# Depthwise and pointwise convolutions on eight cores: another order of the calls in a strip, and 8 KB rows for the pair sum

## The chip, the cores and the metric

One Trainium2 chip, 8 cores. Each core computes 4 of the 32 images and nothing passes between cores. The time is device microseconds of the slowest core, and lower is better.

## The reference

```python
# x: (32, 256, 64, 64) float32, NCHW
edge = relu(bn(dwconv3x3(x, edge_w), ...))            # depthwise 3x3
att  = sigmoid(relu(mean_hw(x) @ fc1_w.T) @ fc2_w.T)  # per image and channel
fused = concatenate([x * att[:, :, None, None], edge], axis=1)
out = einsum('bchw,oc->bohw', fused, fusion_w) + fusion_b
out = bn(out, bn1...)
out = dwconv3x3(out, deform_w)                        # second depthwise 3x3
out = einsum('bchw,oc->bohw', out, balance_w) + balance_b
return bn(out, bn2...) * x
```

## The kernel before

**Tiles.** Channels lie on the 128 partitions, in two chunks (c = 0, 1). An image is cut into 4 strips of 16 rows (1024 values per partition and chunk), so a core goes through 16 strips, k = 0 to 15. All is float32. x is loaded once into `xring`, multiplied in place by the result and stored from there.

**A strip's way.** (1) First depthwise convolution into PSUM (`acc1`): some taps by TensorE with diagonal weights (`conv`, line 277, for c = 0), one tap as a product by ScalarE (`side1_out`, line 470) that GpSimd adds (`add_side1`, line 791), the rest by VectorE (`conv1`, line 663), 6 taps for c = 0 and 7 for c = 1. The last tap of a chunk writes `edge`; ScalarE puts scale and relu on it (`edge_out`, line 458). (2) `w1` on TensorE (lines 330 and 344) in four quarters u = 0..3, and `mix_out` (ScalarE, line 482) after each quarter. (3) Second depthwise convolution: the centre tap begins `acc2` (`begin_acc2`, ScalarE, line 496), VectorE adds 3 taps (`conv2`, line 688), the last of which writes `y`, and the 5 others are products that ScalarE writes to four `terms` tiles of 4 KB per partition (`side_out`, line 510). (4) GpSimd sums these products: `sum_a` (line 801) is one accumulating DMA that adds two tiles to two others, `sum_c` (line 811) an accumulating DMA of one tile, `sum_d` (line 821) an add of the fifth product, which reuses a tile after `sum_a`, and `finish_y` (line 831) adds the sum to `y`. (5) `w2` on TensorE (line 388) in four quarters, and VectorE's `times_x` (line 704) after each; `store` and `load` go through SP.

**Order.** Every engine runs `step(k)` for k = 0 to 17, a list of calls written out by hand; nothing overtakes on an engine. In step k VectorE does `conv1(k + 1)`, `conv2(k - 1)` and `times_x(k - 2)`, TensorE does `w1(k)`, `w2(k - 2)` and `conv(k + 2)`. Calls whose strip or tap doesn't exist do nothing. Everything between engines is by semaphore. What waits for what around the change:

- `conv2(k - 1, c)` waits for `begin_acc2(k - 1, c)`, and from the tap below on for `mix_out(k, 0)` (c = 0) or `mix_out(k, 2)` (c = 1). `begin_acc2(k - 1, 1)` waits for the last tap of `conv2(k - 1, 0)`, since both chunks share `acc2`.
- `sum_a(k, c)` waits for four products, `side_out(k, 0..3, c)`; `sum_c` for `sum_a` to land; `side_out(k, 4, c)` for `sum_a` to land; `sum_d` for `sum_c` to land and for that fifth product; `finish_y` for all of them and for the last tap of `conv2`.
- `w2(k, 0)` waits for `finish_y` of both chunks, for chunk 1 just ahead of its last two matrix passes. `w2(k, 2)` and `w2(k, 3)` wait for `times_x(k, 0)` and `times_x(k, 1)`. A `times_x` waits for its quarter of `w2`.
- `add_side1(k + 1, c)` waits for the last tap of `conv1(k + 1, c)`; `edge_out(k + 1, c)` for `add_side1`.
- Ahead of a new image `squeeze` (TensorE) waits for `times_x(k - 2, 2)`, and `hide` and `attend` (ScalarE) for `squeeze` and `excite`.

In one step GpSimd's order is `sum_c(k-1,0)`, `finish_y(k-2,1)`, `sum_a(k-1,1)`, `add_side1(k+1,0)`, `add_side1(k+1,1)`, `sum_d(k-1,0)`, `sum_c(k-1,1)`, `sum_a(k,0)`, `sum_d(k-1,1)`, `finish_y(k-1,0)`.

Of the kernel before, what the change touches and what calls it, by code (L numbers as in the profile page):

```python
# [39 lines left out]

TERM_HOME = [0, 1, 2, 3, 1]
TERM_BUFS = 2


# [30 lines left out]
def build(nc: bass.Bass, x, params, w1_t, w2_t, fc1_t, fc2_t, out):  # L77
    f32, bf16 = mybir.dt.float32, mybir.dt.bfloat16
    ACT, ALU = mybir.ActivationFunctionType, mybir.AluOpType

    with ExitStack() as ctx:
# [345 lines left out]
        def _(act):  # L427
# [71 lines left out]
            def side_out(k, n, c):  # L499

                if not (exists(k) and n < len(side_taps(k, c))):
                    return
                act.wait_ge(mix_ready[c], 2 * k + 2)
                if n == 0 and exists(k - TERM_BUFS):
                    act.wait_ge(y_ready[c], k - TERM_BUFS + 1)
                if n == 4:
                    act.wait_ge(summed[c]["a"], named_before(k + 1, c, "a"))
                tap = side_taps(k, c)[n]
                at = tap_of(1, tap, c)
                nc.scalar.activation(in_rows(terms[:, c, k % TERM_BUFS, TERM_HOME[n], :]), mix_rows(k, c, tap),  # L510
                                     ACT.Copy, scale=prm[:, at:at + 1]).then_inc(side_ready[c], 1)
# [20 lines left out]
            def sum_middle(k, c):  # L532
                if k >= STRIPS and not last(k):
                    sum_x(k, c)

            def sum_end(k, c):
                if k >= STRIPS and last(k):
                    sum_x(k, c)

            def step(k):  # L540
                side_out(k - 1, 3, 0)
                sum_middle(k + 3, 0)
                begin_acc2(k - 1, 0)
                mix_out(k, 0)
                sum_middle(k + 3, 1)
                side_out(k - 1, 0, 1)
                mix_out(k, 1)
                side1_out(k + 1, 0)
                begin_acc1(k + 2, 0)
                side_out(k - 1, 1, 1)  # L550
                side_out(k - 1, 2, 1)
                mix_out(k, 2)
                side_out(k - 1, 4, 0)
                side_out(k - 1, 3, 1)
                side1_out(k + 1, 1)
                sum_end(k + 4, 0)
                mix_out(k, 3)
                begin_acc2(k - 1, 1)
                begin_acc1(k + 2, 1)
                edge_out(k + 1, 0)  # L560
                sum_end(k + 4, 1)
                side_out(k, 0, 0)
                side_out(k, 1, 0)
                hide(k + 1)
                edge_out(k + 1, 1)
                attend(k + 1)
                side_out(k, 2, 0)
                side_out(k - 1, 4, 1)

            edge_out(0, 0)  # L570
# [15 lines left out]
        def _(dve):  # L586
# [121 lines left out]
            def step(k):  # L708
                conv1(k + 1, 1, 0, 1)
                conv1(k + 1, 0, 0, 1)  # L710
                conv1(k + 1, 0, 1, 2)
                conv1(k + 1, 1, 1, 2)
                conv1(k + 1, 0, 2, 3)
                conv1(k + 1, 1, 2, 3)
                conv1(k + 1, 0, 3, 4)
                conv1(k + 1, 1, 3, 4)
                conv1(k + 1, 0, 4, 5)
                conv1(k + 1, 0, 5, 6)
                conv1(k + 1, 1, 4, 5)
                conv2(k - 1, 0, 0, 1)  # L720
                conv2(k - 1, 0, 1, 2)
                conv1(k + 1, 1, 5, 6)
                conv2(k - 1, 0, 2, 3)
                conv1(k + 1, 1, 6, 7)
                conv2(k - 1, 0, 3, 4)
                conv2(k - 1, 0, 4, 5)
                conv1(k + 1, 0, 6, 7)
                conv2(k - 1, 0, 5, 6)
                times_x(k - 2, 0)
                conv2(k - 1, 0, 6, 7)  # L730
                conv2(k - 1, 0, 7, 8)
                conv1(k + 1, 1, 7, 8)
                conv2(k - 1, 1, 0, 1)
                times_x(k - 2, 1)
                conv2(k - 1, 1, 1, 2)
                times_x(k - 2, 2)
                conv2(k - 1, 1, 2, 3)
                conv2(k - 1, 1, 3, 4)
                conv2(k - 1, 1, 4, 5)
                conv2(k - 1, 1, 5, 6)  # L740
                conv2(k - 1, 1, 6, 7)
                conv1(k + 1, 0, 7, 8)
                times_x(k - 2, 3)
                conv2(k - 1, 1, 7, 8)

            diagonals()
            reduce_x(3, 0)
# [22 lines left out]
        @block.gpsimd  # L770
        def _(pool):
            pool.memset(ident, 0.0).then_inc(ident_ready, 1)
            pool.memset(ones, 1.0)
            pool.wait_ge(ident_ready, 1)
            pool.affine_select(out=ident, in_=ident, compare_op=ALU.not_equal, fill=1.0, base=0,
                               pattern=[[-1, P]], channel_multiplier=1).then_inc(ident_ready, 1)
            for c in range(CHUNKS):
                pool.memset(mix[:, c, 0:PITCH + 1], 0.0)
                pool.memset(mix[:, c, 2 * PITCH:(HEIGHT + 1) * PITCH:PITCH], 0.0)
                zeroed = pool.memset(mix[:, c, (HEIGHT + 1) * PITCH:mix_size], 0.0)  # L780
            zeroed.then_inc(pads_zeroed, 1)

            def add_side1(k, c):

                if not (exists(k) and side1_taps(k, c)):
                    return
                pool.wait_ge(side1_ready[c], sides1_before(k + 1, c))
                pool.wait_ge(acc1_tap[c], taps1_before(k + 1, c))
                col = max(0, -SIDE1[1])
                strip = in_rows(edge[:, k % 2, c, :])[:, :, col:col + WIDTH - 1]  # L790
                nc.gpsimd.tensor_tensor(strip, strip, term1_rows(c), ALU.add).then_inc(side1_added[c], 1)  # L791

            def sum_a(k, c):

                if not (exists(k) and has_sum(k, c, "a")):
                    return
                count = len(side_taps(k, c))
                pairs = 2 if count >= 4 else 1
                pool.wait_ge(side_ready[c], sides_before(k, c) + 2 * pairs)
                tiles = terms[:, c, k % TERM_BUFS, :, :]  # L800
                pool.dma_start(out=tiles[:, 0:2 * pairs:2, :], in_=tiles[:, 1:2 * pairs:2, :], accum_op=ALU.add  # L801
                               ).then_inc(summed[c]["a"], 16)

            def sum_c(k, c):

                if not (exists(k) and has_sum(k, c, "c")):
                    return
                pool.wait_ge(side_ready[c], sides_before(k, c) + 3)
                pool.wait_ge(summed[c]["a"], named_before(k + 1, c, "a"))
                tiles = terms[:, c, k % TERM_BUFS, :, :]  # L810
                pool.dma_start(out=tiles[:, 0, :], in_=tiles[:, 2, :], accum_op=ALU.add  # L811
                               ).then_inc(summed[c]["c"], 16)

            def sum_d(k, c):

                if not (exists(k) and has_sum(k, c, "d")):
                    return
                pool.wait_ge(side_ready[c], sides_before(k + 1, c))
                pool.wait_ge(summed[c]["c"], named_before(k + 1, c, "c"))
                tiles = terms[:, c, k % TERM_BUFS, :, :]  # L820
                nc.gpsimd.tensor_tensor(tiles[:, 0, :], tiles[:, 0, :], tiles[:, 1, :], ALU.add  # L821
                                        ).then_inc(summed[c]["d"], 1)

            def finish_y(k, c):

                if not exists(k):
                    return
                for name in "acd":
                    pool.wait_ge(summed[c][name], named_before(k + 1, c, name))
                pool.wait_ge(acc2_tap[c], taps2_before(k + 1, c))  # L830
                nc.gpsimd.tensor_tensor(y[:, k % 2, c, :], y[:, k % 2, c, :],  # L831
                                        terms[:, c, k % TERM_BUFS, 0, :], ALU.add
                                        ).then_inc(y_ready[c], 1)

            def step(k):
                sum_c(k - 1, 0)
                finish_y(k - 2, 1)
                sum_a(k - 1, 1)
                add_side1(k + 1, 0)
                add_side1(k + 1, 1)  # L840
                sum_d(k - 1, 0)
                sum_c(k - 1, 1)
                sum_a(k, 0)
                sum_d(k - 1, 1)
                finish_y(k - 1, 0)

            for k in range(TOTAL + 2):
                step(k)
# [37 lines left out]
```

## Time and profile before

| | |
|---|---|
| three runs | 484.6, 485.41 and 485.92 us, median 485.41 |
| the profiled execution | 486.22 us, its span 484.3 us on core 5, 1.9 us around the span |
| spans of the eight cores | 477.6 to 484.3 us |
| busy share of the span | TensorE 87%, VectorE 87%, ScalarE 75%, GpSimd 56% |
| queues' share of the 16 DMA engines | accumulating DMAs 54.8%, loads and stores 20.6% |

An engine's busy share is a mean over head, middle and tail. The middle runs from the first tap behind `times_x` of strip 0 (104.34 us) to the end of `times_x` of strip 12 (426.1 us): twelve strips. The page's counts show each matrix product of 512 float32 columns as 2 rows.

### The profile page before, as it was taken

Reading aid. Unit: us, or ns where it says so; the run is one execution under the profiler, and the core shown is the slowest. Engines: PE = TensorE matmul, PEld = TensorE weight load, DVE = VectorE, ACT = ScalarE, POOL = GpSimd, SP = SyncE. Lnnn points to the kernel's source line nnn. Section 1 sums busy time; section 2 is a strip of 40 time slices with the busy share of each in tenths; the row PEclk is TensorE's granted clock in tenths of the full one; section 3 lists DMA queues with packets and bytes.
Section 4 is the critical chain, followed back from the end, with each engine's and each line's share of the span. In section 5 each row is a group of like instructions: output and inputs, shape, how many; then the busy total and the mean of one; then the engine's idle time right before and its main releaser. Section 6 shows DMA issues by size and latency. Waiting matters only on the chain.

```text
span 484.3 us, 3641 instructions; the slowest of 8 cores (477.6 to 484.3 us)
## 1 busy us (share of the span) xinstructions
PE 423.3 (87%) x1004; PEld 182.0 (38%) x1004; DVE 421.5 (87%) x397; ACT 363.0 (75%) x404; POOL 271.6 (56%) x165
## 2 busy tenths in 40 slices
PE   3959897899899979997998989899899999897456
PEld 1424342343443434443443434344343434343122
DVE  2489899999899989999699999989899999965872
ACT  1075799997988978898787979889888888884300
POOL 1000327775849575756648575776659495863710
PEclk9989998999999989999899999999999999999577
DMA  7980068788898979798887979896858888787823
GB/s 176 267 321 1 1 113 146 131 181 220 179 225 171 214 170 230 168 206 204 172 215 131 232 166 224 180 214 120 200 104 173 175 173 174 144 202 147 190 70 116
DMA packets 23044, 82.88 MB, mean 171 GB/s; under 512 B 2400, under 2 KB 2416, under 8 KB 23024
## 3 DMA queue, kind: packets, MB, share of 16 engines
q0 software_dynamic: 12768, 48.24, 54.8%
q1 hardware_dynamic: 10256, 34.41, 20.6%
q8 instruction: 8, 0.13, 0.1%
q14 instruction: 12, 0.10, 0.1%
HBM read 17.63 MB, written 16.78 MB: 71 GB/s over the span
## 4 chain that ended last, share of the span: by engine, by line
DMA 26%; DVE 24%; issue 18%; ACT 11%; PE 11%; POOL 8%; SPq 1%; POOLq 1%; ACTq 0%; DVEq 0%
DMA terms<-terms 23%; DVE ps_acc L663 15%; PE ps_prod L388 7%; ACT terms L510 7%; POOL y L831 4%; DVE ps_acc L688 4%; ACT edge L458 3%; PE ps_acc L277 3%; DMA xring<-in_x 3%; DVE xring L704 2%; DVE y L688 2%; POOL edge L791 2%; POOL terms L801 1%; DVE edge L663 1%; SPq L216 1%
## 5 line engine op out<-in xcount | busy, mean ns | idle before, releaser
L663 DVE SCALAR_TENSOR_TENSOR ps_acc<-xring,prm,ps_acc 128x1008 f32<-128x1008 f32 (+3 forms) x173 | 207.3, 1252 | 5.6 <-ACT ps_acc L447 3.4
L510 ACT ACTIVATE terms<-mix,prm 128x1024 f32<-128x1024 f32 x152 | 165.8, 1138 | 10.1 <-DMA terms<-terms 10.1
L388 PE MATMUL ps_prod<-y,w_all 128*128 128x512 f32 x256 | 129.8, 636 | 36.6 <-POOL y L831 32.7
L344 PE MATMUL ps_prod<-edge,w1e 128*128 128x512 f32 x256 | 122.0, 598 | 5.3 <-ACT edge L458 5.3
L330 PE MATMUL ps_prod<-xring,w1x_att 128*128 128x512 f32 x256 | 121.1, 597 | 0.3 <-ACT mix L482 0.3
L791 POOL TENSOR_TENSOR edge<-edge,term 128x1008 f32<-128x1008 f32 x30 | 74.3, 2725 | 52.0 <-DVE edge L663 52.0
L688 DVE SCALAR_TENSOR_TENSOR ps_acc<-mix,prm,ps_acc 128x1024 f32<-128x1024 f32 x72 | 92.5, 1284 | 5.2 <-ACT ps_acc L496 4.2
L388 PEld LDWEIGHTS ps_prod<-y,w_all 128*128 128x128 f32 x256 | 49.5, 202 | 109.2 <-issue 59.4
L831 POOL TENSOR_TENSOR y<-y,terms 128x1024 f32<-128x1024 f32 x32 | 83.3, 2602 | 12.2 <-DVE y L688 10.2
L821 POOL TENSOR_TENSOR terms<-terms 128x1024 f32<-128x1024 f32 x28 | 75.7, 2703 | 15.9 <-DMA terms<-terms 15.9
L277 PE MATMUL ps_acc<-xring,diag 128*128 128x504 f32 (+1 forms) x152 | 77.0, 629 | 8.2 <-DMA xring<-in_x 8.2
L704 DVE SCALAR_TENSOR_TENSOR xring<-ps_prod,bn,xring 128x512 f32<-128x512 f32 x64 | 47.9, 748 | 32.8 <-PE ps_prod L388 32.8
L344 PEld LDWEIGHTS ps_prod<-edge,w1e 128*128 128x128 f32 x256 | 48.3, 190 | 67.4 <-issue 58.8
L330 PEld LDWEIGHTS ps_prod<-xring,w1x_att 128*128 128x128 f32 x256 | 49.0, 192 | 63.0 <-issue 59.1
L801 POOL DMA_DIRECT2D terms<-terms x32 | 43.0, 1343 | 52.7 <-ACT terms L510 47.9
L482 ACT ACTIVATE mix<-ps_prod,bn 128x512 f32<-128x512 f32 x64 | 49.5, 773 | 27.4 <-PE ps_prod L344 24.0
L811 POOL DMA_DIRECT2D terms<-terms x30 | 27.1, 904 | 67.9 <-DMA terms<-terms 67.6
L458 ACT ACTIVATE edge<-edge,bn 128x1024 f32<-128x1024 f32 x32 | 39.4, 1233 | 27.0 <-DVE edge L663 23.5
L496 ACT ACTIVATE ps_acc<-mix,prm 128x1024 f32<-128x1024 f32 x32 | 35.5, 1109 | 23.0 <-DVE y L688 22.9
L277 PEld LDWEIGHTS ps_acc<-xring,diag 128*128 128x128 f32 x152 | 30.5, 204 | 44.8 <-issue 44.7
L663 DVE SCALAR_TENSOR_TENSOR edge<-xring,prm,ps_acc 128x1024 f32<-128x1024 f32 x32 | 40.9, 1278 | 0.6
L688 DVE SCALAR_TENSOR_TENSOR y<-mix,prm,ps_acc 128x1024 f32<-128x1024 f32 x32 | 40.8, 1275 | 0.2
(46 smaller groups left out, 115.1 us busy)
## 6 DMA issues: line engine op xcount, KB each, us to landing
terms<-terms POOLq DMA_DIRECT2D x30, 1024.0 KB, 8.3
xring<-in_x SPq DMA_DIRECT2D x32, 512.0 KB, 7.2
terms<-terms POOLq DMA_DIRECT2D x32, 512.0 KB, 4.6
out<-xring SPq DMA_DIRECT2D x30, 512.0 KB, 4.5
out<-xring SPq DMA_DIRECT2D x4, 256.0 KB, 2.0
w1x<-in_w_t SPq DMA_DIRECT2D x1, 256.0 KB, 15.1
w1e<-in_w_t SPq DMA_DIRECT2D x1, 256.0 KB, 14.2
w_all<-in_w_t SPq DMA_DIRECT2D x1, 256.0 KB, 15.2
```

The source lines that it names most:

```text
L277: mm = nc.tensor.matmul(in_rows(acc1[c][:, at:at + rows * WIDTH])[:, :, col:col + cols], diag[:, c, n, :], x_rows(k, c, half * HALF_ROWS + ...
L330: mm = nc.tensor.matmul(prod[:, u % 2, :], w1x_att[:, (k // STRIPS) % 2, cc, (u // 2) * P:(u // 2 + 1) * P], x_half(k, 2 * cc + u % 2), st ...
L344: mm = nc.tensor.matmul(prod[:, u % 2, :], w1e[:, cc, (u // 2) * P:(u // 2 + 1) * P], edge[:, k % 2, cc, half * HALF:(half + 1) * HALF], s ...
L388: mm = nc.tensor.matmul(prod[:, u % 2, :], w2_all[:, cc, o * P:(o + 1) * P], y[:, k % 2, cc, half * HALF:(half + 1) * HALF], start=(cc == ...
L458: nc.scalar.activation(strip, strip, ACT.Relu, bias=bn[:, 1, c:c + 1], scale=bn[:, 0, c:c + 1]).then_inc(edge_ready[c], 1)
L510: nc.scalar.activation(in_rows(terms[:, c, k % TERM_BUFS, TERM_HOME[n], :]), mix_rows(k, c, tap), ACT.Copy, scale=prm[:, at:at + 1]).then_ ...
L663: nc.vector.scalar_tensor_tensor(out=home, in0=x_rows(k, c, top + dy, rows, col + dx, cols), scalar=prm[:, at:at + 1], in1=acc, op0=ALU.mu ...
L688: nc.vector.scalar_tensor_tensor(out=in_rows(home), in0=mix_rows(k, c, tap), scalar=prm[:, at:at + 1], in1=in_rows(acc2[:]), op0=ALU.mult, ...
L704: nc.vector.scalar_tensor_tensor(out=x_half(k, u), in0=prod[:, u % 2, :], scalar=shift[:, 4 + o:5 + o], in1=x_half(k, u), op0=ALU.add, op1 ...
L791: nc.gpsimd.tensor_tensor(strip, strip, term1_rows(c), ALU.add).then_inc(side1_added[c], 1)
L821: nc.gpsimd.tensor_tensor(tiles[:, 0, :], tiles[:, 0, :], tiles[:, 1, :], ALU.add).then_inc(summed[c]["d"], 1)
L831: nc.gpsimd.tensor_tensor(y[:, k % 2, c, :], y[:, k % 2, c, :], terms[:, c, k % TERM_BUFS, 0, :], ALU.add).then_inc(y_ready[c], 1)
```

## The change

The order of the calls within `step` changes on ScalarE, VectorE and GpSimd; TensorE's and SP's lists stay. No operation is added or removed. The products' tiles are placed so that `sum_a` adds tiles 2 and 3 to tiles 0 and 1 (rows of 8 KB) and no longer 1 and 3 to 0 and 2 (two rows of 4 KB each).

```diff
-TERM_HOME = [0, 1, 2, 3, 1]
+TERM_HOME = [0, 2, 1, 3, 2]

 # ScalarE
             def step(k):
+                begin_acc1(k + 2, 0)
                 side_out(k - 1, 3, 0)
-                sum_middle(k + 3, 0)
                 begin_acc2(k - 1, 0)
                 mix_out(k, 0)
-                sum_middle(k + 3, 1)
                 side_out(k - 1, 0, 1)
-                mix_out(k, 1)
-                side1_out(k + 1, 0)
-                begin_acc1(k + 2, 0)
                 side_out(k - 1, 1, 1)
                 side_out(k - 1, 2, 1)
+                mix_out(k, 1)
+                sum_middle(k + 3, 0)
+                side_out(k - 1, 3, 1)
+                side1_out(k + 1, 0)
                 mix_out(k, 2)
+                sum_middle(k + 3, 1)
+                side1_out(k + 1, 1)
+                mix_out(k, 3)
+                sum_end(k + 4, 0)
+                begin_acc2(k - 1, 1)
+                sum_end(k + 4, 1)
                 side_out(k - 1, 4, 0)
-                side_out(k - 1, 3, 1)
-                side1_out(k + 1, 1)
-                sum_end(k + 4, 0)
-                mix_out(k, 3)
-                begin_acc2(k - 1, 1)
+                side_out(k, 0, 0)
                 begin_acc1(k + 2, 1)
-                edge_out(k + 1, 0)
-                sum_end(k + 4, 1)
-                side_out(k, 0, 0)
                 side_out(k, 1, 0)
                 hide(k + 1)
-                edge_out(k + 1, 1)
+                edge_out(k + 1, 0)
                 attend(k + 1)
                 side_out(k, 2, 0)
+                edge_out(k + 1, 1)
                 side_out(k - 1, 4, 1)

 # VectorE
             def step(k):
                 conv1(k + 1, 1, 0, 1)
                 conv1(k + 1, 0, 0, 1)
+                conv1(k + 1, 1, 1, 2)
                 conv1(k + 1, 0, 1, 2)
-                conv1(k + 1, 1, 1, 2)
+                conv1(k + 1, 1, 2, 3)
                 conv1(k + 1, 0, 2, 3)
-                conv1(k + 1, 1, 2, 3)
+                conv2(k - 1, 0, 0, 1)
                 conv1(k + 1, 0, 3, 4)
                 conv1(k + 1, 1, 3, 4)
                 conv1(k + 1, 0, 4, 5)
+                conv2(k - 1, 0, 1, 2)
                 conv1(k + 1, 0, 5, 6)
                 conv1(k + 1, 1, 4, 5)
-                conv2(k - 1, 0, 0, 1)
-                conv2(k - 1, 0, 1, 2)
-                conv1(k + 1, 1, 5, 6)
                 conv2(k - 1, 0, 2, 3)
-                conv1(k + 1, 1, 6, 7)
                 conv2(k - 1, 0, 3, 4)
                 conv2(k - 1, 0, 4, 5)
+                conv2(k - 1, 0, 5, 6)
                 conv1(k + 1, 0, 6, 7)
-                conv2(k - 1, 0, 5, 6)
+                conv1(k + 1, 1, 5, 6)
                 times_x(k - 2, 0)
                 conv2(k - 1, 0, 6, 7)
-                conv2(k - 1, 0, 7, 8)
-                conv1(k + 1, 1, 7, 8)
+                conv1(k + 1, 1, 6, 7)
                 conv2(k - 1, 1, 0, 1)
                 times_x(k - 2, 1)
...

 # GpSimd
-                pool.dma_start(out=tiles[:, 0:2 * pairs:2, :], in_=tiles[:, 1:2 * pairs:2, :], accum_op=ALU.add
+                pool.dma_start(out=tiles[:, 0:pairs, :], in_=tiles[:, 2:2 + pairs, :], accum_op=ALU.add
...
-                pool.dma_start(out=tiles[:, 0, :], in_=tiles[:, 2, :], accum_op=ALU.add
+                pool.dma_start(out=tiles[:, 0, :], in_=tiles[:, 1, :], accum_op=ALU.add
...
-                nc.gpsimd.tensor_tensor(tiles[:, 0, :], tiles[:, 0, :], tiles[:, 1, :], ALU.add
+                nc.gpsimd.tensor_tensor(tiles[:, 0, :], tiles[:, 0, :], tiles[:, 2, :], ALU.add
...
             def step(k):
+                sum_a(k - 1, 1)
+                finish_y(k - 2, 1)
+                add_side1(k + 1, 0)
                 sum_c(k - 1, 0)
-                finish_y(k - 2, 1)
-                sum_a(k - 1, 1)
-                add_side1(k + 1, 0)
                 add_side1(k + 1, 1)
+                sum_c(k - 1, 1)
                 sum_d(k - 1, 0)
-                sum_c(k - 1, 1)
                 sum_a(k, 0)
+                finish_y(k - 1, 0)
                 sum_d(k - 1, 1)
-                finish_y(k - 1, 0)
```

## Rows read from the trace of the kernel before

**Rows 1.** Engine busy time, granted clock and DMA share over twelve strips, core 5

```profile
104.34:426.10 321.76, 300.52 (x731) 129.95 (x730) 304.67 (x277) 275.59 (x305) 215.34 (x121) 0.98 0.83 183
```

**Rows 2.** Groups of VectorE in 104.34:426.1, busy, mean, idle and its releaser

```profile
L663 DVE SCALAR_TENSOR_TENSOR ps_acc<-xring,prm,ps_acc 128x1008 f32<-128x1008 f32 (+3 forms) x132 | 157.9, 1252 | 1.9 <-PE ps_acc L277 1.5
L688 DVE SCALAR_TENSOR_TENSOR ps_acc<-mix,prm,ps_acc 128x1024 f32<-128x1024 f32 x48 | 61.6, 1284 | 0.8 <-ACT ps_acc L496 0.2
L704 DVE SCALAR_TENSOR_TENSOR xring<-ps_prod,bn,xring 128x512 f32<-128x512 f32 x49 | 36.6, 748 | 14.5 <-PE ps_prod L388 14.5
```

**Rows 3.** GpSimd in time, one strip (start us, us, instruction, wait)

```profile
270.94 1.21 POOL L801 DMA_DIRECT2D terms<-terms  x1 [2.01 <-ACT terms L510]
...
282.76 0.90 POOL L811 DMA_DIRECT2D terms<-terms  x1 [3.39 <-DMA terms<-terms]
283.36 2.68 POOL L831 TENSOR_TENSOR y<-y,terms 128x1024 f32<-128x1024 f32 x1
285.68 1.54 POOL L801 DMA_DIRECT2D terms<-terms  x1
286.47 5.03 POOL L791 TENSOR_TENSOR edge<-edge,term 128x1008 f32<-128x1008 f32 x2
```

**Rows 4.** The chain that ended last, one piece in that strip (start us, us)

```profile
270.94 11.23 DMA terms<-terms
```

**Rows 5.** TensorE in time, the same strip

```profile
269.10 1.88 PE L330 MATMUL ps_prod<-xring,w1x_att 128*128 128x512 f32 x4
...
286.10 1.13 PE L388 MATMUL ps_prod<-y,w_all 128*128 128x512 f32 x2 [2.25 <-POOL y L831]
```

**Rows 6.** VectorE in time, the same strip

```profile
268.28 10.83 DVE L663 SCALAR_TENSOR_TENSOR ps_acc<-xring,prm,ps_acc 128x1008 f32<-128x1008 f32 x9
...
281.52 2.61 DVE L688 SCALAR_TENSOR_TENSOR ps_acc<-mix,prm,ps_acc 128x1024 f32<-128x1024 f32 x2
...
287.59 0.75 DVE L704 SCALAR_TENSOR_TENSOR xring<-ps_prod,bn,xring 128x512 f32<-128x512 f32 x1
...
294.13 0.75 DVE L704 SCALAR_TENSOR_TENSOR xring<-ps_prod,bn,xring 128x512 f32<-128x512 f32 x1 [0.50 <-PE ps_prod L388]
```

**Rows 7.** ScalarE in time, the same strip

```profile
272.74 0.78 ACT L482 ACTIVATE mix<-ps_prod,bn 128x512 f32<-128x512 f32 x1 [0.19 <-PE ps_prod L344]
...
289.43 1.24 ACT L458 ACTIVATE edge<-edge,bn 128x1024 f32<-128x1024 f32 x1 [0.54 <-POOL edge L791]
290.58 2.18 ACT L510 ACTIVATE terms<-mix,prm 128x1024 f32<-128x1024 f32 x2
...
293.80 3.22 ACT L510 ACTIVATE terms<-mix,prm 128x1024 f32<-128x1024 f32 x3
```

**Rows 8.** VectorE in time where a new image begins

```profile
240.29 0.75 DVE L704 SCALAR_TENSOR_TENSOR xring<-ps_prod,bn,xring 128x512 f32<-128x512 f32 x1 [1.45 <-PE ps_prod L388]
...
242.71 9.66 DVE L663 SCALAR_TENSOR_TENSOR ps_acc<-xring,prm,ps_acc 128x1008 f32<-128x1008 f32 x8 [0.49 <-PE ps_acc L277]
```

**Rows 9.** ScalarE in time, the same place

```profile
241.84 3.21 ACT L510 ACTIVATE terms<-mix,prm 128x1024 f32<-128x1024 f32 x3
```

**Rows 10.** Accumulating DMAs by size, median us from issue to landing

```profile
terms<-terms POOLq DMA_DIRECT2D x30, 1024.0 KB, 8.3
...
terms<-terms POOLq DMA_DIRECT2D x32, 512.0 KB, 4.6
```

**Rows 11.** DMA share and rate while one pair sum travels

```profile
270.90:282.20 11.30, 11.30 (x28) 5.05 (x27) 11.27 (x10) 9.07 (x12) 5.89 (x3) 1.00 1.00 255
```

**Rows 12.** VectorE in time at the head

```profile
74.70 2.61 DVE L688 SCALAR_TENSOR_TENSOR ps_acc<-mix,prm,ps_acc 128x1024 f32<-128x1024 f32 x2 [1.10 <-ACT ps_acc L496]
```

**Rows 13.** GpSimd in time at the tail

```profile
439.73 1.58 POOL L801 DMA_DIRECT2D terms<-terms  x1
...
454.56 2.35 POOL L831 TENSOR_TENSOR y<-y,terms 128x1024 f32<-128x1024 f32 x1 [1.77 <-issue]
```

**Rows 14.** VectorE in time at the tail

```profile
470.21 0.75 DVE L704 SCALAR_TENSOR_TENSOR xring<-ps_prod,bn,xring 128x512 f32<-128x512 f32 x1
```

More of the change, by code:

```diff
@@ L717, in step @@
                 conv1(k + 1, 0, 4, 5)
+                conv2(k - 1, 0, 1, 2)
                 conv1(k + 1, 0, 5, 6)
                 conv1(k + 1, 1, 4, 5)
-                conv2(k - 1, 0, 0, 1)
-                conv2(k - 1, 0, 1, 2)
-                conv1(k + 1, 1, 5, 6)
                 conv2(k - 1, 0, 2, 3)
-                conv1(k + 1, 1, 6, 7)
                 conv2(k - 1, 0, 3, 4)
                 conv2(k - 1, 0, 4, 5)
+                conv2(k - 1, 0, 5, 6)
                 conv1(k + 1, 0, 6, 7)
-                conv2(k - 1, 0, 5, 6)
+                conv1(k + 1, 1, 5, 6)
                 times_x(k - 2, 0)
                 conv2(k - 1, 0, 6, 7)
-                conv2(k - 1, 0, 7, 8)
-                conv1(k + 1, 1, 7, 8)
+                conv1(k + 1, 1, 6, 7)
                 conv2(k - 1, 1, 0, 1)
                 times_x(k - 2, 1)
+                conv2(k - 1, 0, 7, 8)
+                conv1(k + 1, 0, 7, 8)
                 conv2(k - 1, 1, 1, 2)
                 times_x(k - 2, 2)
+                conv1(k + 1, 1, 7, 8)
                 conv2(k - 1, 1, 2, 3)
@@ L741, in step @@
                 conv2(k - 1, 1, 6, 7)
-                conv1(k + 1, 0, 7, 8)
+                conv2(k - 1, 1, 7, 8)
                 times_x(k - 2, 3)
-                conv2(k - 1, 1, 7, 8)
             diagonals()
```

## The prediction

> **What bounds the kernel now.** I cut out the middle first, because head and tail blur the shares. Twelve strips take 321.76 us, 26.8 each, and in them VectorE is busy 304.67 us, TensorE 300.52, ScalarE 275.59, the DMA engines 0.83 of the time, 22.3 us a strip [rows 1]. Nobody is full, so the question is what VectorE waits for. Its groups by line say: 14.5 us in `times_x` for TensorE's `w2`, 1.5 us in `conv1` for TensorE's `conv`, 0.2 us for ScalarE; 16.2 us for other engines in all [rows 2].
>
> Then one strip in order of time. TensorE stands idle once, 2.25 us, in the middle of `w2(k-2,0)`, waiting for `finish_y` [rows 5]. `finish_y(k-2,1)` had nothing left to wait for; it stood in GpSimd's queue behind `sum_c(k-1,0)`, which waited 3.39 us for the pair sum of another chunk to land [rows 3]. The chain of waits shows this as a ring that closes once a strip. The pair sum travels 11.23 us [rows 4]. Behind it GpSimd goes from 282.76 to 289.4 through `sum_c`, `finish_y`, the issue of `sum_a(k-1,1)` and the first `add_side1` [rows 3], 6.7 us with 0.6 ahead of it. ScalarE's `edge_out` waits for that add at 289.43, and its queue from there to the end of `side_out(k,3,0)`, which lets the next pair sum go, takes 7.6 us to 297.02 [rows 7]. 11.2 + 0.6 + 6.7 + 7.6 is 26.1, near the 26.52 us from 268.28 to the end of the strip, 294.80 (294.13 + 0.67) [rows 6]. So the bound is VectorE's list, stretched by a ring through GpSimd and the pair sum.
>
> **The change, part by part.** I walk one steady strip in the new order, with time 0 at VectorE's first tap. Durations are starts of neighbours: nine taps last 10.83, so 1.19 a tap; `times_x` 0.67 (0.75 less the overlap); a tap that needs the result of the one directly before it 1.33 (2.61 - 1.28) [rows 6]; a product on ScalarE 1.05 (2.18 / 2) [rows 7]; an add on GpSimd 2.3 to 2.5 (5.03 / 2; 283.36 to 285.68) [rows 3]; a pass of TensorE 0.43 [rows 5].
>
> *VectorE.* 19 taps and 4 `times_x`. Three taps of the old list follow their own predecessor directly (c = 0 taps 1 and 5 of `conv1`, tap 1 of `conv2`); in the new one none does. 3 x 0.14 = 0.42 us saved a strip, 5.0 in twelve. The list alone then needs 19 x 1.19 + 4 x 0.67 = 25.3, a little less where rows are cut at an image's edge: 25.1. The taps of interest start at: `conv2(k-1,0)` tap 0 at 7.1, last of `edge` c = 0 at 13.1 (end 14.4), `y` c = 0 at 15.5 (16.7), `times_x` 0 at 17.8, last of `edge` c = 1 at 18.5 (19.8), `conv2(k-1,1)` at 19.7, `times_x` 1 at 20.9, 2 at 22.7, 3 at 24.6.
>
> The VectorE page of the Trainium skill ("VectorE: DVE Perf Modes", The DRAIN you can't avoid) says the flush between two instructions is the same with and without a semaphore between them. By it the 5.0 us would be nothing and the sum 5 us higher; by the rows a dependent neighbour costs 0.14 more, and I go by them [rows 6].
>
> *GpSimd.* This is where the gain is. `sum_a(k-1,1)` and `finish_y(k-2,1)` now stand first, `sum_c(k-1,0)` behind them and `add_side1`. `sum_a(k-1,1)` waits for ScalarE's fourth product of c = 1: `mix_out(k,0)` at 4.46 as now (272.74 - 268.28), for it waits for TensorE [rows 7]; three products, `mix_out(k,1)`, a channel sum of about 1.05 and the fourth product end it at 11.1. Issue to 12.0, `finish_y(k-2,1)` to 14.5. TensorE begins `w1` at 0.8 and has 32 passes, 13.7 us, so it reaches `w2(k-2,0)` at 14.5 and the chunk 1 part at 15.4; before, that part began at 17.8 (286.10) [rows 5]. The 2.25 us go. What is queued behind the new wait: `add_side1(k+1,0)`, ready at 14.4 and run 14.5 to 17; `sum_c(k-1,0)` at 17; `add_side1(k+1,1)` 19.9 to 22.4; `sum_c(k-1,1)` 22.5; `sum_d` to about 27; `sum_a(k,0)` at 27.8 when ScalarE has its product; `finish_y` and `sum_d` to 33.5. The next `sum_a` is due at 36.2, so GpSimd has 2.7 us to spare.
>
> *ScalarE.* `begin_acc2(k-1,1)` waits for `y` at 16.7; from there two `begin`s, five products and two `edge_out`s end at 26.8, 1.7 in the next strip. `side_out(k,3,0)` and `begin_acc2` end at 3.8, ahead of `mix_out` at 4.46. That `mix_out` ends at 5.2 and the earlier `conv2` tap wants it at 7.1: 1.9 us to spare, where it had 8. `edge_out(k+1,0)` moved late is hidden under TensorE's first quarter.
>
> *What is late next.* `times_x` 0 to 3 are ready 1.5, 2, 2 and 1 us early, so VectorE becomes the bound. What stays is the start of an image, three times in the middle: `squeeze` waits for `times_x` 2 in both orders and delays `times_x` 3 by 1.45 and a tap by 0.49 [rows 8], 5.8 us. There ScalarE gets one `edge_out` more behind `attend`, 1.15 us on a queue that starts its products at 241.84 [rows 9]; the products, `edge_out`, `begin_acc2` and `mix_out` end at 241.84 + 3 x 1.05 + 1.15 + 1.1 + 0.8 = 248.0, the tap begins at 242.71 + 5 x 1.19 = 248.7. Middle: 16.2 - 5.8 + 5.0 = 15.4 us.
>
> *The 8 KB rows.* Bytes are the same. The trace has no row over 4 KB. From below: the fixed part of a row is paid half as often, and the time from issue to landing, 8.3 us for 1 MB against 4.6 for half of it [rows 10], leaves 7.4 us in proportion to bytes, so at most about 1 us less. From above: twice the time per row gained nothing would be 7 us more. Nothing of a gain counts, since `sum_c` takes the landing at 17 and the issue is at 2.8: 14 us for a trip of 11.2, three of them cover. I take 0. A loss of up to 3 us is hidden by the same cover.
>
> *Head and tail.* In step 1 the 1.10 us wait for `begin_acc2` [rows 12] goes, `conv2`'s earlier first tap waits about 0.8 for `mix_out`; with the five dependent neighbours saved in steps 1 and 2 (0.7) and one wait of `times_x` 3 like that at 294.13 (0.5) [rows 6], 1.5 us. In the tail the pair sum of (14,1), issued at 439.73 behind `finish_y`, held `finish_y(14,1)` until 454.56 [rows 13]; it now goes right behind ScalarE's fourth product, some 6 us earlier. `finish_y(14,1)` is then held by `sum_a(15,1)` ahead of it, which waits for two products behind `y`(14,1) and `begin_acc2`, and ends at about 453.8 where it ended at 456.9 (454.56 + 2.35), 3.1 sooner. VectorE's last `times_x` of strip 14, at 470.21 [rows 14], stands behind it and behind its own six taps; I estimate 3.6 us sooner, with 1 us by which step 15 gets its `w2` earlier in it.
>
> Sum: 15.4 + 1.5 + 3.6 = 20.5. The profiled execution took 486.22 us (span 484.3), which is 0.8 above the median of 485.41. 485.4 - 20.5 = 464.9. The walk has no jitter, and gaps of 0.2 to 0.5 us in `times_x` are common now; I leave 2 us for them: 467.
>
> **The rivals.** *Half the gain.* Transfers crowd. While a pair sum travels now, the engines are at share 1.00 and 255 GB/s [rows 11]; 22.3 us of work in 25.1 is 0.89, and in the new order `sum_a(k-1,1)` starts at 12 while the other still travels and `sum_c(k-1,0)` queues behind it. If `sum_c` lands after 27, `sum_d`, `sum_a` and then everything slips. At 0.6 us a strip: 475. For it: the 11.23. Against: 2.7 us of slack.
>
> *Slower by the wide rows.* Place: the two pair sums. The DMA work passes the old strip of 26.8 when each pair sum takes 2.3 us more than its some 7, a third. At half more it is 29.3 us a strip, 2.5 x 14 = 35 us more: 520. Against: both forms move 1 MB in whole rows. Beside it stands the skill's "DMA: Bandwidth & Descriptors" (SWDGE vs HWDGE vs iDMA), which prefers packets of at most 4096 B and switches queues between packets; no run here shows more.
>
> *No change.* `sum_a` ahead of `finish_y` becomes the new blocker: if ScalarE's fourth product ends at 14.5 and not at 11.1, the add ends where it ends now. Then only the dependent taps are won, less the new `conv2` waits: 484. It takes 3.4 us of delay that I don't find.
>
> *The neighbours save nothing*, as the skill's page has it: 472.
>
> *More.* The start of an image also gets better, and waits vanish wholly: 460.
>
> **How the numbers follow.** My forecast 0.58 (463 to 470), half the gain 0.17, neighbours free 0.07, more 0.07, no change 0.04, slower 0.07. From 461 to 477 about 0.8. A difference under 0.3% can't be told from none. Faster 0.90, same 0.03, slower 0.07.
>
> **What would show it.** Right: no wait of `w2` for `finish_y` in the middle, `times_x` waits 14.5 down to some 5 at the image starts, strips of 25.1, no pair of VectorE taps 1.33 apart, last `times_x` group 20 us sooner. Wrong: `sum_a(k-1,1)` waiting past 12 us for ScalarE, a pair sum over 14 us, `conv2` tap 0 waiting for `mix_out`, or the DMA share at 1.00 for whole strips.

## The result, and the profile after

The changed kernel takes 469.6 us (median of 4 executions; before 485.5, also 4). The ratio is 0.966, with an interval of 0.9622 to 0.9699. On another chip, in `changed_3` below, it is 0.9643 (0.9608 to 0.9677). The profiled execution took 469.08 us, its span 467.2 us on core 5. Ratios leave out executions in which some cores ran at a lower clock; where a kernel had too few others, its undisturbed cores are read instead.

The page after (busy time, share of the span, instructions), its queue of accumulating DMAs and their median time from issue to landing, which answer to [rows 10]:

```profile
PE 421.9 (90%) x1004; PEld 181.9 (39%) x1004; DVE 416.0 (89%) x397; ACT 359.7 (77%) x404; POOL 261.0 (56%) x165
...
q0 software_dynamic: 8928, 48.24, 52.5%
...
terms<-terms POOLq DMA_DIRECT2D x30, 1024.0 KB, 7.3
...
terms<-terms POOLq DMA_DIRECT2D x32, 512.0 KB, 5.1
```

The same twelve strips, from the first tap behind `times_x` of strip 0 to the end of `times_x` of strip 12, as [rows 1]; then VectorE's groups in them, as [rows 2]:

```profile
102.45:410.90 308.45, 298.59 (x731) 129.42 (x730) 299.56 (x277) 273.36 (x305) 206.51 (x121) 0.99 0.82 191
```

```profile
L663 DVE SCALAR_TENSOR_TENSOR ps_acc<-xring,prm,ps_acc 128x1008 f32<-128x1008 f32 (+3 forms) x132 | 157.7, 1250 | 1.8 <-PE ps_acc L277 1.8
L688 DVE SCALAR_TENSOR_TENSOR ps_acc<-mix,prm,ps_acc 128x1024 f32<-128x1024 f32 x48 | 61.5, 1280 | 0.0
L704 DVE SCALAR_TENSOR_TENSOR xring<-ps_prod,bn,xring 128x512 f32<-128x512 f32 x49 | 36.5, 744 | 7.1 <-PE ps_prod L388 7.1
```

The middle is 13.3 us shorter (321.76 - 308.45). VectorE's busy time in it fell by 5.1 (304.67 to 299.56) and its idle time by 8.2, from 17.1 (321.76 - 304.67) to 8.9. Head and tail gave 1.9 us each: the middle starts at 102.45 where it started at 104.34, and the span is 17.1 shorter in all. VectorE now works 97% of the middle (299.56 / 308.45).

One strip without a new image, beside [rows 3, 5, 6]: VectorE, TensorE, GpSimd, each in time (start us, us, instruction, wait).

```profile
179.56 7.07 DVE L663 SCALAR_TENSOR_TENSOR ps_acc<-xring,prm,ps_acc 128x1008 f32<-128x1008 f32 x6
...
196.88 0.74 DVE L704 SCALAR_TENSOR_TENSOR xring<-ps_prod,bn,xring 128x512 f32<-128x512 f32 x1
...
203.62 0.75 DVE L704 SCALAR_TENSOR_TENSOR xring<-ps_prod,bn,xring 128x512 f32<-128x512 f32 x1
```

```profile
193.24 1.88 PE L388 MATMUL ps_prod<-y,w_all 128*128 128x512 f32 x4
```

```profile
182.21 0.87 POOL L801 DMA_DIRECT2D terms<-terms  x1 [2.60 <-ACT terms L510]
...
190.14 0.87 POOL L801 DMA_DIRECT2D terms<-terms  x1 [2.34 <-ACT terms L510]
190.75 2.66 POOL L831 TENSOR_TENSOR y<-y,terms 128x1024 f32<-128x1024 f32 x1
193.68 2.15 POOL L791 TENSOR_TENSOR edge<-edge,term 128x1008 f32<-128x1008 f32 x1 [0.27 <-DVE edge L663]
195.76 0.90 POOL L811 DMA_DIRECT2D terms<-terms  x1
```

Read with 179.56 as time 0, `sum_a(k-1,1)` is issued at 10.6 behind ScalarE's product, its `finish_y` begins at 11.2, `w2` runs its four passes from 13.7 with no wait in the middle (`x4` in one piece, where [rows 5] shows a part of 2 behind 2.25 us), and `sum_c` finds its data landed. The four `times_x` start without a wait, the last at 24.06; the strip is 24.72 us long (178.90 to 203.62), in uncut rows 25.13.

What is left stands at the start of an image, where [rows 8] has 1.45 and 0.49. TensorE at the second of the three, then VectorE:

```profile
227.39 0.54 PE L296 MATMUL ps_prod<-sums,fc 128*16 128x1 f32 x16 [2.14 <-DVE xring L704]
227.86 3.26 PE L388 MATMUL ps_prod<-y,w_all 128*128 128x512 f32 x4
```

```profile
231.16 0.75 DVE L704 SCALAR_TENSOR_TENSOR xring<-ps_prod,bn,xring 128x512 f32<-128x512 f32 x1 [2.73 <-PE ps_prod L388]
```

```profile
126.03:128.01 1.98, 1.98 (x8) 0.74 (x5) 0.57 (x1) 1.29 (x2) 1.20 (x1) 1.00 1.06 203
227.86:231.12 3.26, 3.26 (x8) 1.00 (x5) 0.57 (x1) 1.29 (x2) 1.18 (x1) 0.59 1.03 190
```

Two stretches, the four passes of `w2` behind `squeeze` at the first and at the second image start: 1.98 us at a granted clock of 1.00, and 3.26 us at a mean of 0.59, most of it at the lower level (1.2 and not 2.4 GHz). Ahead of the first TensorE had stood 1.52 us, ahead of the second 2.14. Over all eight cores, four passes took 3.26 to 3.64 us in 9 of 16 places behind 2.14 us of idling, in 1 of 8 behind 1.52, and in none of 24 in the kernel before, where the idling was 0.21 to 0.95. In `changed_3` it was 9 of 16 and 2 of 8, and in `order_only_2` (both below) 3 of 6 behind 1.52, so the shorter gap isn't safe. TensorE reaches the point earlier now and `squeeze` waits for the same `times_x` 2, so the wait is longer, and behind it the granted clock is lower in these places.

### The profile page after: what moved, and what is told of

It reads as the page before. It is cut to its first block, busy times and chain, and to the rows that moved or that the text cites. A ratio compares the mean times of both kernels' runs of the same rounds, so it can differ in the third digit from the quotient of the medians.

```text
span 467.2 us, 3641 instructions; the slowest of 8 cores (462.4 to 467.2 us)
## 1 busy us (share of the span) xinstructions
PE 421.9 (90%) x1004; PEld 181.9 (39%) x1004; DVE 416.0 (89%) x397; ACT 359.7 (77%) x404; POOL 261.0 (56%) x165
## 3 DMA queue, kind: packets, MB, share of 16 engines
q0 software_dynamic: 8928, 48.24, 52.5%
## 4 chain that ended last, share of the span: by engine, by line
DVE 43%; PE 22%; issue 19%; DMA 7%; POOL 5%; ACT 1%; SPq 1%; POOLq 1%; DVEq 0%
DVE ps_acc L663 26%; PE ps_prod L388 7%; DVE ps_acc L688 6%; PE ps_prod L330 5%; PE ps_prod L344 5%; DVE edge L663 5%; DMA terms<-terms 4%; PE ps_acc L277 4%; DVE xring L704 4%; DMA xring<-in_x 3%; POOL y L831 3%; DVE y L688 2%; POOL terms L821 2%; SPq L216 1%; POOL edge L791 1%
## 5 line engine op out<-in xcount | busy, mean ns | idle before, releaser
L388 PE MATMUL ps_prod<-y,w_all 128*128 128x512 f32 x256 | 128.5, 635 | 18.3 <-POOL y L831 14.3
L791 POOL TENSOR_TENSOR edge<-edge,term 128x1008 f32<-128x1008 f32 x30 | 65.7, 2189 | 84.0 <-DVE edge L663 83.8
L831 POOL TENSOR_TENSOR y<-y,terms 128x1024 f32<-128x1024 f32 x32 | 84.5, 2641 | 11.0 <-DVE y L688 10.7
L277 PE MATMUL ps_acc<-xring,diag 128*128 128x504 f32 (+1 forms) x152 | 75.9, 622 | 8.5 <-DMA xring<-in_x 8.5
L801 POOL DMA_DIRECT2D terms<-terms x32 | 28.6, 895 | 92.9 <-ACT terms L510 92.9
L821 POOL TENSOR_TENSOR terms<-terms 128x1024 f32<-128x1024 f32 x28 | 73.9, 2639 | 1.2 <-DMA terms<-terms 1.2
L704 DVE SCALAR_TENSOR_TENSOR xring<-ps_prod,bn,xring 128x512 f32<-128x512 f32 x64 | 47.7, 745 | 22.9 <-PE ps_prod L388 22.9
L470 ACT ACTIVATE term<-xring,prm 128x1008 f32<-128x1008 f32 x30 | 33.9, 1130 | 0.0
```

The lines of the kernel that those rows point to most:

```text
L277: mm = nc.tensor.matmul(in_rows(acc1[c][:, at:at + rows * WIDTH])[:, :, col:col + cols], diag[:, c, n, :], x_rows(k, c, half * HALF_ROWS + ...
L388: mm = nc.tensor.matmul(prod[:, u % 2, :], w2_all[:, cc, o * P:(o + 1) * P], y[:, k % 2, cc, half * HALF:(half + 1) * HALF], start=(cc == ...
L704: nc.vector.scalar_tensor_tensor(out=x_half(k, u), in0=prod[:, u % 2, :], scalar=shift[:, 4 + o:5 + o], in1=x_half(k, u), op0=ALU.add, op1 ...
```

## The experiments

### The change again, and its two halves

`changed_again` is the changed kernel. `order_only` has the new lists and the old tiles, `rows_only` the old lists and the new tiles:

```diff
 # order_only, against the changed kernel (rows_only: these lines alone, against the kernel before)
-TERM_HOME = [0, 2, 1, 3, 2]
+TERM_HOME = [0, 1, 2, 3, 1]
...
-pool.dma_start(out=tiles[:, 0:pairs, :], in_=tiles[:, 2:2 + pairs, :], accum_op=ALU.add
+pool.dma_start(out=tiles[:, 0:2 * pairs:2, :], in_=tiles[:, 1:2 * pairs:2, :], accum_op=ALU.add
...
```

`dve_old` is the changed kernel with VectorE's old list, in which a tap stands directly behind its own predecessor three times a strip; the rest of the list moves back too, `times_x` 3 ahead of the last tap among it:

```diff
 # dve_old, one of the places
-                conv2(k - 1, 0, 0, 1)
...
+                conv2(k - 1, 0, 0, 1)
+                conv2(k - 1, 0, 1, 2)
```

> The changed kernel once more, on the chip of the three below, so that they can be compared with it. It was 0.966 of the kernel before; both theories expect 0.963 to 0.970.

> The new order on all engines with the old tiles, pair sums in rows of 4 KB. Theory 'the order does it, the pair sum has cover': a pair sum takes about 1 us longer (8.3 where the changed kernel shows 7.3), nothing waits for it, and the time is that of the changed kernel within 0.3%, 0.963 to 0.969. Rival 'the wide rows carry part of the gain': 12 strips get 0.5 to 1 us longer, 0.98, and the add or the fifth product shows waits for the pair sum.

> The old order with the wide rows. Theory 'ring through the pair sum': in the old order the pair sum's trip lies on the ring, so 1 us less of it shortens those strips that the ring sets, by some 0.5 to 1 us each in about ten: 0.980 to 0.990. Rival 'the list of VectorE alone bounds': no more than 0.3%, 0.997 to 1.0.

> The changed kernel with VectorE's old list; ScalarE's and GpSimd's are new. Theory 'neighbours': the waits for TensorE stay gone, the three dependent neighbours a strip come back at 0.14 us each, 13 to 16 strips: 5 to 6.5 us more than the changed kernel, 0.977 to 0.981 of the kernel before. Rival 'the flush is the same with and without a semaphore': as the changed kernel, 0.966. A third way: VectorE's old list doesn't fit the new lists of the others and waits of its own come up, above 0.985.

The chip of these runs granted TensorE 0.88 to 0.91 in every profiled execution, where the others grant about 0.96. Medians: before 494.84 (17 runs), changed 492.52 (8), order 495.94 (11), rows 493.0 (12; ratio 0.996, 0.9906 to 1.0014), VectorE's old list 493.45 (6). By these medians the changed kernel gains 0.5% here. A stretch of 27 us of it, core 4:

```profile
178.00:205.00 27.00, 27.00 (x57) 11.65 (x56) 25.12 (x24) 23.15 (x27) 17.23 (x11) 0.89 0.83 195
```

TensorE is busy through all of it at 0.89, VectorE 25.12 us. At this clock TensorE sets the strip, and how well the others are ordered hardly counts. These runs don't separate the parts, so I repeated them elsewhere.

### The halves at a clock of 0.96

> The new order with the old tiles (rows of 4 KB) again, beside the changed kernel; its first runs were on a chip that granted TensorE 0.88 to 0.91 to every kernel, where TensorE sets the strip. At a granted clock of 0.96: theory 'the order does it, the pair sum has cover', the time of the changed kernel within 0.3%, 0.963 to 0.969 of the kernel before, pair sums about 1 us longer. Rival 'the wide rows carry part of the gain': 0.98.

> The changed kernel beside it, for the comparison. At a granted clock of 0.96: 0.963 to 0.970. At 0.89 the twelve strips are TensorE's and it is 0.995, as in its last runs.

Both on one chip, before 487.2 (14 runs). The order alone: 482.83, ratio 0.9918 (0.9881 to 0.9956). Whole: 470.2, ratio 0.9643 (0.9608 to 0.9677). Putting the 4 KB rows back costs 2.75 points, 13 us. The prediction has nothing for it, and both expectations for this run missed, the cover's (0.963 to 0.969) and the rival's (0.98). The waits of the order alone (core 6; engine, line, waited for: us in total, times, longest):

```profile
POOL terms L801 <- issue: 57.3, 13, 7.1
...
DVE xring L704 <- PE ps_prod L388: 34.5, 20, 7.2
PE ps_prod L388 <- POOL y L831: 30.8, 14, 6.1
```

The changed kernel has no wait of the first kind: its 31 waits of L801 are all for ScalarE. Here thirteen `sum_a` follow 57.3 us of idling that ends with no releaser in the records. Only a part of it is a late issue: they stand at least 31.1 us behind the end of ScalarE's last product before them, 1.2 to 4.3 each, and until then they wait for ScalarE as in the changed kernel. One strip of GpSimd, the product that its second `sum_a` needs, and what TensorE and VectorE make of it:

```profile
188.73 1.23 POOL L801 DMA_DIRECT2D terms<-terms  x1 [1.50 <-ACT terms L510]
189.52 2.85 POOL L831 TENSOR_TENSOR y<-y,terms 128x1024 f32<-128x1024 f32 x1
191.84 2.85 POOL L821 TENSOR_TENSOR terms<-terms 128x1024 f32<-128x1024 f32 x1
200.47 1.21 POOL L801 DMA_DIRECT2D terms<-terms  x1 [5.78 <-issue]
201.25 2.82 POOL L831 TENSOR_TENSOR y<-y,terms 128x1024 f32<-128x1024 f32 x1
...
205.65 1.40 POOL L811 DMA_DIRECT2D terms<-terms  x1
```

```profile
196.10 1.14 ACT L510 ACTIVATE terms<-mix,prm 128x1024 f32<-128x1024 f32 x1
```

```profile
204.13 1.12 PE L388 MATMUL ps_prod<-y,w_all 128*128 128x512 f32 x2 [2.40 <-POOL y L831]
```

```profile
205.29 0.75 DVE L704 SCALAR_TENSOR_TENSOR xring<-ps_prod,bn,xring 128x512 f32<-128x512 f32 x1 [1.72 <-PE ps_prod L388]
```

ScalarE's fourth product had ended at 197.24 (196.10 + 1.14); the pair sum was issued 3.2 us later, where in the strip of the changed kernel shown above it is 0.36 (189.78 to 190.14). The trace of the transfers says what it goes by. The DMA issued in a narrow stretch around 188.73, and its time to landing:

```profile
terms<-terms POOLq DMA_DIRECT2D x1, 1024.0 KB, 11.4
```

188.73 + 11.4 is 200.13, and the second pair sum goes at 200.47, 0.3 us behind that landing. All thirteen places are like this: the landing of the first pair sum and the issue of the second lie 0.26 to 0.36 us apart, whether the first took 8.0 us (82.0 to 90.3, at the head) or 12.1 (161.4 to 173.8). On the other seven cores it is the same: no second pair sum of 1 MB is issued ahead of the first one's landing. In the changed kernel the second is issued while the first travels: 190.14, in the strip shown, against a first one issued at 182.21 whose time to landing is

```profile
terms<-terms POOLq DMA_DIRECT2D x1, 1024.0 KB, 8.9
```

so 191.11; in the next strip 214.86 against 207.00 + 10.1 = 217.10, 2.2 us ahead of it; in 12 strips 0.3 to 2.2 us ahead. So it is shown that with rows of 4 KB GpSimd doesn't issue a second pair sum until the first has landed, and with rows of 8 KB it does.

Why is not shown. It isn't that only one accumulating DMA may be on its way: with 4 KB rows, too, `sum_c` goes at 205.65 while the pair sum of 200.47 travels until 208.37 (7.9 us). A pair sum is 256 rows of 4 KB or 128 of 8 KB, and `sum_c` is 128 of 4 KB, so 256 + 128 rows were under way together and 256 + 256 never. Room for descriptors, by the number of rows, would explain it; a run with more of the room that the kernel sets aside for them (`dynamic_dma_scratch_size=1024`) would tell, and wasn't tried.

The 13 us aren't the late issue alone. The first pair sum of a strip also travels longer, 11.4 us here and 8.9 in the changed kernel's strip; over all cores and strips the mean is 9.1 us, and 8.2 in `changed_3` on the same chip. An estimate from these rows: issued 0.36 us behind its product, the second would have gone at 197.6; it went at 200.47, 2.9 us later. Had the first landed in 8.9 us, it would have gone at 197.9 (188.73 + 8.9 + 0.3) even with the wait for the landing. So most of the delay in this strip takes both, the slower landing and a second issue that waits for it. No run separates the two.

### The other two, at a clock of 0.97

> The old order with the wide rows, again, for a granted clock of 0.96. Theory 'ring through the pair sum': about 1 us less of trip, 0.5 to 1 us less in the strips that the ring sets: 0.980 to 0.990. Rival 'the list of VectorE alone bounds': 0.997 to 1.0.

> The changed kernel with VectorE's old list, again, for a granted clock of 0.96. Theory 'neighbours': three dependent neighbours a strip at 0.14 us, 5 to 6.5 us more than the changed kernel, 0.977 to 0.981. Rival 'the flush is the same with and without a semaphore': 0.966. Third: waits of its own, above 0.985.

Both on one chip, before 498.26 (11 runs; its five undisturbed ones 484.63 to 487.09). Rows alone: ratio 0.9805 (0.9747 to 0.9863), as the ring would have it (0.980 to 0.990). Its waits, core 0:

```profile
POOL terms L811 <- DMA terms<-terms: 62.4, 17, 7.6
...
PE ps_prod L388 <- POOL y L831: 25.4, 12, 6.5
DVE xring L704 <- PE ps_prod L388: 23.6, 15, 6.8
```

The ring of [rows 3, 4] is still there, 62.4 us at `sum_c`, but it turns faster: a pair sum lands in 7.4 us (median) where it took 8.3 [rows 10], and its issue takes 0.98 us on the mean where it took 1.34. VectorE's waits for `w2` fall from 32.8 to 23.6 us. The order alone saves 0.8% and the rows alone 2.0%; the product of the two ratios is 0.9725, and together they give 0.9643, which the intervals hardly set apart from it. The order takes the landing out of the ring; with the rows the first pair sum lands sooner, and the second doesn't wait for it.

VectorE's old list in the changed kernel: ratio 0.9727 (0.9695 to 0.9759), 0.7 to 0.8 points above the changed kernel's 0.966 and 0.9643, some 3.3 to 4 us. These two are of other chips, and the interval of the first overlaps it. It lies between the expectation for the neighbours (0.977 to 0.981) and the rival's 0.966, and meets neither. Its trace, core 1, has the dependent neighbours again, as [rows 6]:

```profile
191.54 2.61 DVE L688 SCALAR_TENSOR_TENSOR ps_acc<-mix,prm,ps_acc 128x1024 f32<-128x1024 f32 x2
```

VectorE is busy 420.0 us in it, on each of the four undisturbed cores, and 416.0 in the changed kernel. The forecast was 5.0 in the middle and 0.7 in the head. The run puts back the whole list, so the neighbours' own price is in those 4 us, not all of it for certain; and VectorE waits less for `w2` in it, 19.4 us and not 22.9, so not all of a busy time comes out in the time of the kernel.

### The image start: TensorE's order

TensorE's list is not part of the change. `squeeze_late` lets the last quarter of `w2` go ahead of `squeeze`; `fill` keeps them and puts work of `conv` in the gap ahead of `squeeze`:

```diff
 # squeeze_late
-                squeeze(k + 1)
                 w2(k - 2, 3)
+                squeeze(k + 1)
 # fill
                 conv(k + 2, 1, 0, 0)
+                conv(k + 2, 0, 0, 1)
+                conv(k + 2, 0, 1, 1)
                 squeeze(k + 1)
                 w2(k - 2, 3)
                 conv(k + 2, 1, 1, 0)
                 excite(k + 1)
-                conv(k + 2, 0, 0, 1)
                 conv(k + 2, 1, 0, 1)
-                conv(k + 2, 0, 1, 1)
```

> The changed kernel with TensorE's squeeze behind the last quarter of w2 and no longer ahead of it. At each of three image starts times_x 3 waited 1.45, 2.73 and 2.89 us and a tap 0.49 to 0.85. Theory 'the wait for times_x 2 stands ahead of w2': those waits of times_x go, 7 us less than the changed kernel at most, 0.951 to 0.957 of the kernel before. Rival 'ScalarE is late instead': attend and what is behind it on ScalarE set the next strip, and less than 2 us are won, 0.962 or more.

> The changed kernel with two matrix products of conv moved ahead of squeeze, into TensorE's idle time there. Theory 'the clock': the wait for times_x 2 stays, but TensorE is idle about 0.4 us and not 2.14 ahead of squeeze, so the four passes behind it take 1.98 us in every core and not 3.3 to 3.6 in ten of 24; times_x 3 waits 1.45 us three times and the tap behind it not at all: 3 to 4.5 us less than the changed kernel, 0.957 to 0.960. Rival 'the slow passes come from something else than the idle time': they stay at 3.3 us or more in some cores and only the waits of the tap go, 1.5 us, 0.963.

`squeeze_late` has the ratio 0.9532 (0.9485 to 0.9579), as expected, with executions of 462.24, 463.1 and 463.7 us: faster than both kernels, 1.1% to 1.3% below the changed one. Its image start on TensorE (core 3):

```profile
225.91 1.98 PE L388 MATMUL ps_prod<-y,w_all 128*128 128x512 f32 x4 [0.20 <-DVE xring L704]
227.85 0.54 PE L296 MATMUL ps_prod<-sums,fc 128*16 128x1 f32 x16
```

The quarter no longer stands behind `squeeze`, which waits for `times_x` 2 where the quarter needs only `times_x` 1. No `times_x` waits there, and VectorE's waits for `w2` are 16.4 us in 7 places, against 22.9 in 9.

`fill` gives no ratio (8 executions, 477.53 to 518.75 us). The undisturbed cores of the profiled one take 464.8 to 468.1 us, near the changed kernel's 462.4 to 467.2, so the 3 to 4.5 us expected of it aren't there. It shows the clock by itself (core 2):

```profile
227.77 0.54 PE L296 MATMUL ps_prod<-sums,fc 128*16 128x1 f32 x16 [0.45 <-DVE xring L704]
228.24 1.98 PE L388 MATMUL ps_prod<-y,w_all 128*128 128x512 f32 x4
```

With 0.45 us of idling ahead, the passes take 1.98 us in all twelve places of the undisturbed cores. The gain is spent elsewhere, since the two products now stand ahead of the last quarter of `w2` in every strip:

```profile
DVE xring L704 <- PE ps_prod L388: 25.4, 19, 6.4
```

### One engine's list alone

The kernel before, with GpSimd's new list (`pool_only`) or ScalarE's new list (`act_only`) and nothing else:

```diff
 # pool_only (GpSimd)
             def step(k):
+                sum_a(k - 1, 1)
+                finish_y(k - 2, 1)
+                add_side1(k + 1, 0)
                 sum_c(k - 1, 0)
-                finish_y(k - 2, 1)
-                sum_a(k - 1, 1)
-                add_side1(k + 1, 0)
...
 # act_only (ScalarE)
                 mix_out(k, 0)
...
                 side_out(k - 1, 0, 1)
+                side_out(k - 1, 1, 1)
+                side_out(k - 1, 2, 1)
                 mix_out(k, 1)
+                sum_middle(k + 3, 0)
+                side_out(k - 1, 3, 1)
...
```

> The kernel before with GpSimd's new list alone. Theory 'the new list of GpSimd works only with ScalarE's': with ScalarE's old list the fourth product of chunk 1 comes behind the fifth of chunk 0, which waits for the pair sum, so the pair sum of chunk 1 and finish_y behind it end no earlier than now: 0.99 to 1.01. Rival 'finish_y behind sum_c was all': most of the waits for TensorE go, 0.975.

> The kernel before with ScalarE's new list alone. Theory 'ring': GpSimd still holds finish_y behind sum_c, which waits for the pair sum, and the ring stays: 0.99 to 1.01. ScalarE now gives edge_out for chunk 0 later, and it closes one turn of the ring no sooner. Rival 'ScalarE's order was all': 0.975.

`pool_only` takes 541.72 to 561.8 us, with no ratio. Its cores with a granted clock of 0.93 to 0.946 take 508.9 to 520.3 us, where before takes 477.6 to 484.3: 5% to 9% slower, outside both expectations. Core 2 of it:

```profile
185.67 1.22 POOL L801 DMA_DIRECT2D terms<-terms  x1 [10.51 <-ACT terms L510]
```

```profile
POOL terms L801 <- ACT terms L510: 144.9, 30, 10.6
...
PE ps_prod L388 <- POOL y L831: 59.3, 17, 6.1
```

ScalarE's old list makes that product after `side_out(k-1,4,0)` and `mix_out(k,2)`, so the first call of GpSimd's list waits 10.5 us and `finish_y` and both `add_side1` stand behind it. `act_only` is 505.6 us (492.19 to 525.39), with no ratio; the four undisturbed cores of the profiled execution have spans of 479.4 to 488.7 us beside the 477.6 to 484.3 of before, so no gain, and GpSimd still waits 62.1 us for landings ahead of `sum_c` (core 4). GpSimd's list does away with the ring, but only with ScalarE's behind it.

## Why the forecast held, and which steps did not

**The bound and the ring: right.** The wait of `w2` for `finish_y` in the middle is gone, `sum_c` waits for no landing in a steady strip, and VectorE works 97% of the middle.

**The walk of the strip: right, for the kernel with both parts.** Forecast and measured from the first tap: `sum_a(k-1,1)` at 11.1 and 10.6, `w2` at 14.5 and 13.7, `times_x` 0 and 3 at 17.8 and 17.3, 24.6 and 24.1; the strip 25.1 and 24.72 to 25.13.

**The dependent neighbours: right in the middle.** Forecast 5.0; VectorE's busy time fell by 5.1, and the run with the old list cost 3.3 to 4 us and 4.0 of busy time. The Trainium skill ("VectorE: DVE Perf Modes", The DRAIN you can't avoid) found eight copies equally long with a semaphore after each and with one after the last. The trace of these taps differs, and it decides here: a neighbour that needs the one ahead starts 1.33 us after it, another 1.19 [rows 6].

**"The 8 KB rows ... I take 0": wrong, the step that failed.** Taken out of the changed kernel they cost 13 us. Two things were missed. One is the landing: its median came down from 8.3 to 7.3 us, inside the 1 us that the lower bound allowed; I counted it at nothing because of the cover in the new order, and in the old order, where the landing is in the ring, rows alone give 2.0%. The other takes the cover away: the walk has `sum_a(k-1,1)` issued by 12 while the pair sum issued at 2.8 still travels until 14, and the trace of before never has two pair sums of 1 MB on their way. I weighed only how they would share the engines, not whether the second could be issued. With 4 KB rows it waits for the first to land and goes at 14.3, 3.2 us behind its product, near the 3.4 us of delay that the rival *No change* asks for. That rival describes the order alone: it said 484, and 0.9918 of 485.4 is 481.4. So the forecast holds only with the 8 KB rows, which it took for an ornament; in this step it came out by luck. The lesser rival *half the gain* missed: transfers at a share of 0.82 held nothing up.

The Trainium skill ("DMA: Bandwidth & Descriptors", SWDGE vs HWDGE vs iDMA) prefers packets of at most 4096 B. Here the queue's packets fell from 12768 to 8928 with the 8 KB rows, 128 fewer for each of the 30 pair sums, these landed sooner, 7.3 against 8.3 us, and the kernel with them was faster in either order, so the measurement decides against it.

**The image starts: mis-sized.** Forecast 5.8 us of waits, three times 1.45 + 0.49; measured 8.9 (7.1 + 1.8), 3.1 more. The walk kept the old wait and didn't ask what TensorE does in the gap: it comes earlier, stands 2.14 us in two of three places, and its next four passes take 3.26 and 3.40 us in place of 1.98, which is 2.7 of the 3.1.

**The head: right**, 1.9 against 1.5. **The tail: mis-sized by the same thing.** Forecast 3.6. From `times_x` of strip 12 to that of strip 14 VectorE gained 3.3, but the last fourteen passes of `w2`, behind a wait like the one before, took longer; TensorE's last piece after, then the same of before:

```profile
454.42 9.29 PE L388 MATMUL ps_prod<-y,w_all 128*128 128x512 f32 x14 [6.08 <-POOL y L831]
```

```profile
472.86 7.98 PE L388 MATMUL ps_prod<-y,w_all 128*128 128x512 f32 x14 [5.94 <-POOL y L831]
```

The granted clock is 0.67 in the one and 0.78 in the other. 1.3 us went there, and 1.9 stayed.

In the sum: 15.4 + 1.5 + 3.6 = 20.5 forecast, 13.3 + 1.9 + 1.9 = 17.1 measured. The 2 us left for jitter met 3.4 us, little of them jitter: the middle's 2.1 and the tail's 1.7, most of it TensorE's clock, less 0.4 of the head.

## What to carry to other kernels

When a new order puts two transfers on their way at once that never were before, the trace of before can't price it: ask whether the second can be issued at all, and count the rows of each as well as the bytes. Before you read idle time with no named releaser as one thing, look when the awaited work ended inside it. When an engine gets ahead, see where it stands next and for how long, since TensorE can come back from a gap at half its clock. An order written out for several engines is one change: a list moved alone can cost more than the whole brings.

## What the runs showed of the hardware

- Two accumulating DMAs of 1 MB from GpSimd: with 4 KB rows the second was issued 0.26 to 0.36 us after the first had landed, 13 times of 13, 1.2 to 4.3 us behind ScalarE's last product; with 8 KB rows 0.3 to 2.2 us ahead of the landing in 12 strips. A third one of 512 KB in 4 KB rows did go while one of 1 MB travelled (205.65, landing 208.37).
- A pair sum of 1 MB landed in 8.3 us (median) in 4 KB rows and in 7.3 in 8 KB rows. An issue of a pair sum behind a wait took 1.22 us with 4 KB rows and 0.87 with 8 KB.
- TensorE behind a gap: behind 2.14 us of idling the next four passes took 3.26 to 3.68 us and not 1.98 in 9 of 16 places (9 of 16 again in `changed_3`), behind 1.52 us in 1 of 8 (2 of 8, and 3 of 6 in `order_only_2`), behind up to 0.95 us in 0 of 24.
- The same change gains 3.4% to 3.6% on chips that grant TensorE 0.96, and 0.5% by the medians on one that grants 0.88 to 0.91.
